# Second attention: VectorE takes the output product one slot behind TensorE, the add to X and its statistics in two later slots

## The chip, the cores and the metric

The kernel runs on one core of a Trainium2 chip. The metric is the device time of one execution in microseconds (us); the median of several executions counts. A core has TensorE (matmul, with weight loads beside it), VectorE, ScalarE, GpSimd, and SyncE, which here only issues DMAs. In the rows they are called PE (weight loads: PEld), DVE, ACT, POOL and SP. TensorE reads from SBUF and writes to PSUM, whose banks the other engines empty.

## The reference

The input x has 8 sequences of 256 rows of 256 numbers, and the context as many. Four blocks follow one another, each added to x: an attention over the context in which each position attends among its 16 heads, a quantised feed-forward block, a second attention, and eight experts of which each row takes one. The change is in the second attention, on the layer-normed rows, 16 heads of 16 numbers over the 256 positions of the same sequence:

```python
Q = proj(layernorm(x), Wq, bq); K = proj(ctx, Wk, bk); V = proj(ctx, Wv, bv)
scores = einsum('bhqd,bhkd->bhqk', Q, K) / sqrt(16)
out = einsum('bhqk,bhkd->bhqd', softmax(scores), V)
x = x + (concat(out) @ Wo.T + bo)
```

The experts then need the layernorm of the new x, that is, mean and variance of each row.

## The kernel before

X stays in SBUF for the whole kernel as 16 tiles of 128 rows. The second attention goes round by round, one sequence (v = 0 to 7, two tiles) to a round, and a round has 16 slots, one for each head h. Rounds 1 to 6 are a loop with two rounds to a pass; rounds 0 and 7 are written out. Every engine has its own list of instructions, which it works in the order written, and the engines meet through semaphores alone.

In slot h TensorE makes the scores of head h (L2201, two matmuls), which VectorE needs for the row maxima (`row_max`, L1657). Four heads behind, it makes the scores a second time, turned and with the maxima subtracted (`second_scores`, L2213 and L2215), for ScalarE's exponential (L1114); in every fourth slot it weighs the values of four heads (`weigh`, L2229). The scores of head h go to the bank that the maximum of head h-2 has read, so they wait for `max_done` of that head. In every fourth slot (h = 3, 7, 11, 15) VectorE splits the four maxima into two bf16 parts (`max_parts`, L1665 and L1667), TensorE turns them (`turn_maxima`, L2237), and VectorE copies the result back (L1692); the second scores of the next slots need it.

Between these, a plan written by hand (`PLAN`) puts side steps into the slots: for the sequence after this one the normalising, the projection and the splitting into parts; for the sequence before this one the turning back of the attention's result, and the output product. The side steps have two PSUM banks, and TensorE starts a step on a bank only when the step before on that bank has been emptied.

```python
PLAN = {1: ("turn z",), 3: ("project",), 5: ("back 0", "back 1"), 6: ("parts 4",), 7: ("turn out", "parts 5"),
        8: ("output",), 9: ("parts 6",), 10: ("parts 7",), 11: ("parts 0",), 12: ("parts 1",),
        13: ("parts 2",), 15: ("parts 3",)}
```

Parts 1, 3, 5 and 7 and the output share the bank that VectorE empties (copies of parts: L548); parts 0, 2, 4 and 6 go through the other bank and ScalarE. For "output", TensorE makes eight matmuls (L2175) in slot 8, and VectorE, in its slot 8, does three things in a row: it adds the bias out of PSUM (L1637, which frees the bank), adds the sum to X (L1641), and takes the statistics of the two new tiles (L1644, twice). Each of the three waits for the end of the one before.

The order of a slot on VectorE is: the maximum of the slot's head, then work of the plan, then in every fourth slot the copy of the turned maxima. The last round has no next sequence; in its place the first twelve tiles are normalised and turned for the experts' router (L1229, L2182, L2189). After it the last output product is made and taken by itself. SyncE stores tiles of X to DRAM when the add of the sixth and of the last sequence is done (L810 and L811).

Of the kernel before, what the change touches and what calls it, by code (L numbers as in the profile page):

```python
# [11 lines left out]
ALU = mybir.AluOpType  # L12
ACT = mybir.ActivationFunctionType
AX = mybir.AxisListType
ds = bass.ds
# [7 lines left out]
class Count:  # L23
# [11 lines left out]
    def wait(self):  # L35
        self.eng.wait_ge(self.sem, self.base + self.n)
# [39 lines left out]
def build(nc, A, out):  # L76
    x, ctx_in = A["x"], A["ctx_1024"]
    B, S, D = x.shape
# [15 lines left out]
    with es:  # L94
        def sb(name, shape, dt=F32):
            return es.enter_context(nc.sbuf_tensor(name, shape, dt))

        def sem(name):
            return es.enter_context(nc.semaphore(name))
# [6 lines left out]
        X = sb("X", [P, T, D])  # L106
# [4 lines left out]
        stats = sb("stats", [P, T, 6])  # L111
# [245 lines left out]
        HP = S // P  # L357
# [43 lines left out]
        yo = ok[1].rearrange("p a b -> p (a b)")[:, 0:512].rearrange("p (h d) -> p h d", h=HP)  # L401
# [25 lines left out]
        x3_done = sem("x3_done")  # L427
# [29 lines left out]
        def planned(h, before, after):  # L457

            return ([step for step in PLAN.get(h, ()) if (before if step in FINISH else after)]
                    + ([] if after else ROUTE.get(h, [])))  # L460
# [40 lines left out]
        before = sb("before", [P, P])  # L501
# [27 lines left out]
        xb = [om[k].rearrange("p a b -> p (a b)")[:, 0:D] for k in range(2)]  # L529
# [16 lines left out]
        def turned_copy(copy, par, m, k):  # L546

            return copy(stackT[par][m // 4][:, 4 * (m % 4):4 * (m % 4) + 4, :].rearrange("p h n -> p (h n)"),  # L548
                        side[k][0:NP6, :].bitcast(BF16))
# [648 lines left out]
        def _(dve):  # L1198
            st = Count(dve, dve_step)
# [32 lines left out]
            def x_tile(t):  # L1232
                return X[:, ds(t, 1), :].rearrange("p a d -> p (a d)")
# [224 lines left out]
            for cc in range(NCH):  # L1458
                dve.wait_ge(xm_ready, cc + 1)
                v = zT[:, :, cc * CH:cc * CH + CH]  # L1460
# [124 lines left out]
            def rest_parts(v, w, half=0, par=0):  # L1585
                dve.wait_ge(high_ready, HP * (v + 1)) if w == 0 else dve.wait_ge(k_high, v + 1)
                src = key_rows(par, half) if w else qkf[:, 0]
                dve.tensor_tensor(both[:, 32 * w:32 * w + 32, :], src.rearrange("p h (j d) -> p (h j) d", d=HD),
                                  stack[:, w, :, 2, :], ALU.subtract).then_inc(rest_ready, 1)

            def low_parts(v, w):
                dve.wait_ge((mid_ready, k_mid)[w], v + 1)
                dve.wait_ge(rest_ready, 2 * v + 2 - w)
                dve.tensor_tensor(parts(w, "low")[:, :, 0, :], both[:, 32 * w:32 * w + 32, :],  # L1594
                                  stack[:, w, :, 5, :], ALU.subtract).then_inc(low_ready, 1)
# [13 lines left out]
            def zs(b):  # L1609

                wait(dve, pe6, steps[0].now())
                for h in range(HP):
                    ins = dve.tensor_scalar(zz[:, h, :], x_tile(HP * b + h), mean[:, ds(HP * b + h, 1)],
                                            rstd[:, ds(HP * b + h, 1)], ALU.subtract, ALU.mult)
                ins.then_inc(zz_ready, 1)

            def side_step(step, v, par):

                k = BANK[step]
                n = steps[k].next()  # L1620
                if step == "project":

                    wait(dve, high_ready, HP * v)
                    dve.wait_ge(pe7, n)
                    dve.tensor_tensor(qkf[:, 0], side[1].rearrange("p (h d) -> p h d", h=HP),
                                      bqk[:, 0:1, :].broadcast_to((P, HP, D)), ALU.add).then_inc(ev7, 1)
                elif step in ("back 0", "back 1"):
                    dve.wait_ge(pe_side[k], n)
                    o = side[k].rearrange("p (h v) -> p h v", v=VW)
                    st.mark(dve.reciprocal(den[:, k, :], o[:, :, HD]))  # L1630
                    st.wait()
                    dve.tensor_tensor(on[:, k, :].rearrange("p (j d) -> p j d", d=HD), o[:, :, 0:HD],
                                      den[:, k, :].unsqueeze(2).broadcast_to((P, H, HD)), ALU.mult)\
                       .then_inc(ev_side[k], 1)
                elif step == "output":
                    dve.wait_ge(pe6, n)
                    dve.tensor_tensor(yo, side[0].rearrange("p (h d) -> p h d", h=HP),  # L1637
                                      bvo[:, 1:2, :].broadcast_to((P, HP, D)), ALU.add).then_inc(ev6, 1)
                    dve.wait_ge(ev6, n)
                    xb = X[:, ds(HP * (v - 2), HP), :]  # L1640
                    dve.tensor_tensor(xb, xb, yo, ALU.add).then_inc(x3_done, 1)  # L1641
                    dve.wait_ge(x3_done, v - 1)
                    for h in range(HP):
                        st.mark(dve.bn_stats(stats[:, ds(HP * (v - 2) + h, 1), :].rearrange("p a d -> p (a d)"),  # L1644
                                             x_tile(HP * (v - 2) + h)))
                elif step.startswith("logits"):
                    q = int(step[7:])
                    dve.wait_ge(pe6, n)
                    dve.tensor_tensor(lg[:, 2 * q:2 * q + 2, :], side[0][:, 0:2 * E].rearrange("p (t e) -> p t e", e=E),
                                      brB[:].unsqueeze(1).broadcast_to((P, 2, E)), ALU.add).then_inc(ev6, 1)  # L1650
                elif step.startswith("parts") and k == 0:
                    dve.wait_ge(pe6, n)
                    turned_copy(dve.tensor_copy, par, int(step[6:]), 0).then_inc(ev6, 1)

            def row_max(v, h):
                dve.wait_ge(s1_done, H * v + h + 1)
                dve.tensor_reduce(negm[:, :, h], s_bank[h % 2], AX.X, ALU.max, negate=True).then_inc(max_done, 1)  # L1657

            def max_parts(v, g):


                part = [nst[:, :, 32 * k + LAG * g:32 * k + LAG * (g + 1)] for k in range(2)]
                m = negm[:, :, LAG * g:LAG * (g + 1)]
                dve.wait_ge(max_done, H * v + LAG * (g + 1))
                st.mark(dve.tensor_copy(part[0], m))  # L1665
                st.wait()
                dve.tensor_tensor(part[1], m, part[0], ALU.subtract).then_inc(neg_ready, 1)  # L1667

            def route_row(t):
                normalise(t, Z[:, t, :]).then_inc(zr_ready, 1)  # L1670

            def round_(v, par, half, before=True, after=True):
                for h in range(H):
                    row_max(v, h)
                    if after and h == 0:
                        zs(v + 1)
                    if not after and h == 2:
                        norm_stats(6, 0, EARLY)
                    if not after and 2 < h < EARLY + 3:
                        route_row(h - 3)  # L1680
                    g = h // LAG
                    if h % LAG == LAG - 1:
                        max_parts(v, g)
                    todo = planned(h, before, after)
                    first = len(todo) - 1 if h % LAG == LAG - 1 else len(todo)
                    first = max(first, 0)
                    for step in todo[:first]:
                        side_step(step, v + 1, 1 - par)
                    if h % LAG == LAG - 1:

                        dve.wait_ge(neg_turned, NG * v + g + 1)
                        dve.tensor_copy(negT[g % 2], NEGB).then_inc(negt_ready, 1)  # L1692
                    for step in todo[first:]:
                        side_step(step, v + 1, 1 - par)
                    if after and h == 2:
                        rest_parts(v + 1, 1, half, 1 - par)
                    if after and h == 4:
                        low_parts(v + 1, 1)
                    if after and h == 5:
                        rest_parts(v + 1, 0)  # L1700
                    if after and h == 7:
                        low_parts(v + 1, 0)
# [17 lines left out]
            round_(B - 1, 1, 0, after=False)  # L1720
            for step in FINISH:
                side_step(step, B + 1, 1)


            norm_stats(7, EARLY, T)
# [24 lines left out]
            a, b = cum_a, cum_b  # L1750
            step = 1
            while step < T:
# [3 lines left out]
                a, b = b, a  # L1756
# [11 lines left out]
            a, b = n_cum, n_tmp  # L1768
            step = 1
            while step < E:  # L1770
# [3 lines left out]
                a, b = b, a  # L1774
# [601 lines left out]
```

## Time and profile before

| what | value |
|---|---|
| median of 3 runs | 803.76 us (803.51 to 804.77) |
| profiled execution, its own time | 804.43 us |
| its span, first to last instruction | 802.4 us |
| TensorE busy | 646.9 us (81%) |
| VectorE busy | 530.1 us (66%) |
| ScalarE busy | 418.2 us (52%) |
| GpSimd busy | 211.0 us (26%) |
| mean granted TensorE clock | 0.908 |

Busy shares are means over all four blocks and tell little of one of them. What a step is worth shows in the timeline of its own slots: an idle stretch is printed in brackets, with what ended it, and the stretch whose end everything later waits for is the one that counts. The granted clock is the share of its full 2.4 GHz that TensorE was given; 0.5 is 1.2 GHz.

### The profile page before, as it was taken

How to read it: one execution, taken by the hardware profiler on the slowest of the kernel's cores; microseconds unless marked ns; L12 is line 12 of the kernel's file. 1: busy time of each engine (PE TensorE's matmuls, PEld its weight loads, DVE VectorE, ACT ScalarE, POOL GpSimd, SP SyncE). 2: the span in 40 equal slices, each digit the busy share in tenths (PEclk: the TensorE clock that was granted, in tenths of full speed). 3: DMA queues.
4: the chain of work that ended last, by engine and by line, in shares of the span. 5: the costliest groups of instructions: out<-in, count | busy, mean ns of one | idle time of the engine just before them, and what ended most of it. 6: DMA issues, size and time to landing. Idle time of an engine off the chain costs nothing.

```text
span 802.4 us, 16284 instructions
## 1 busy us (share of the span) xinstructions
PE 646.9 (81%) x5592; PEld 489.3 (61%) x5593; DVE 530.1 (66%) x1167; ACT 418.2 (52%) x662; POOL 211.0 (26%) x247
## 2 busy tenths in 40 slices
PE   4479879885999957899478898888898794289996
PEld 4367757664444446688256666666666573279995
DVE  8778777677436999445457687786776643635553
ACT  7468767664348979533245565564555432012221
POOL 1362949000004840100221120120120000045662
PEclk9689999996999969999779999999999877579999
DMA  8740000001000010000500000000006122033320
GB/s 209 191 105 2 3 1 2 2 2 53 0 0 0 0 54 0 1 0 0 209 1 2 2 2 1 0 0 0 0 7 228 54 79 106 0 90 93 109 94 22
DMA packets 28566, 34.60 MB, mean 43 GB/s; under 512 B 6034, under 2 KB 23700, under 8 KB 28388
## 3 DMA queue, kind: packets, MB, share of 16 engines
q1 hardware_dynamic: 25572, 25.79, 10.9%
q0 software_dynamic: 2944, 8.13, 3.3%
q8 instruction: 33, 0.54, 0.3%
q14 instruction: 17, 0.14, 0.1%
HBM read 25.72 MB, written 7.47 MB: 41 GB/s over the span
## 4 chain that ended last, share of the span: by engine, by line
PE 56%; DVE 20%; ACT 11%; issue 6%; SPq 3%; DMA 2%; DVEq 1%; POOL 0%; ACTq 0%; POOLq 0%
PE PS L2048 6%; PE PS L2315 5%; PE PS L2116 5%; PE PS L2325 5%; PE PS L2229 4%; DVE negm L1657 3%; PE PS L2089 3%; PE PS L2213 2%; PE PS L2160 2%; PE PS L2201 2%; PE PS L1925 2%; PE PS L2215 2%; PE PS L2175 2%; DMA arena<-in_L_ffn_w_down_dram 2%; PE PS L2150 2%
## 5 line engine op out<-in xcount | busy, mean ns | idle before, releaser
L1657 DVE TENSOR_REDUCE negm<-PS 128x2 f32<-128x512 f32 x128 | 86.2, 684 | 11.6 <-PE PS L2201 10.9
L2048 PE MATMUL PS<-zT,wspace 128*128 (+1 forms) x192 | 84.4, 602 | 2.8 <-DVE zT L1461 2.8
L2213 PE MATMUL PS<-arena 96*128 96x256 bf16 x256 | 66.7, 285 | 2.5 <-ACT sig L1114 1.8
L1114 ACT ACTIVATE pt_more<-PS 128x512 f32<-128x512 f32 x64 | 38.3, 598 | 57.0 <-PE PS L2215 55.4
L2048 PEld LDWEIGHTS PS<-zT,wspace 128*128 128x128 f32 x192 | 37.0, 194 | 49.0 <-issue 40.6
L2215 PE MATMUL PS<-sig,select_row 96*128 96x256 bf16 x256 | 66.5, 285 | 0.0
L2201 PE MATMUL PS<-arena 96*128 96x256 bf16 x256 | 51.0, 283 | 7.7 <-DVE negm L1657 5.6
L889 ACT ACTIVATE sig<-PS 128x512 f32<-128x512 f32 x64 | 38.4, 600 | 35.8 <-PE PS L1977 35.7
L1313 DVE TENSOR_REDUCE neg<-PS 128x4 f32<-128x512 f32 x64 | 43.9, 686 | 16.5 <-PE PS L1945 16.0
L740 POOL DMA_INDIRECT arena<-rows_zx,row_src x23 | 24.9, 1081 | 109.2 <-DVE row_src L1824 102.5
L2160 PE MATMUL PS<-identb,zT 128*96 128x128 bf16 x512 | 42.0, 230 | 13.1 <-DVE zT L1594 6.8
L1465 DVE TENSOR_REDUCE amax<-arena (+1 forms) x48 | 32.7, 681 | 29.0 <-ACT arena L962 28.9
L675 POOL CAST zT<-arena 128x1536 bf16 (+1 forms) x8 | 11.8, 1471 | 141.4 <-DVE arena L548 141.3
L1176 ACT ACTIVATE wspace<-PS,b1T 128x128 f32<-128x128 f32 x46 | 14.4, 364 | 65.9 <-PE PS L2315 65.9
L2160 PEld LDWEIGHTS PS<-identb,zT 128*96 128x96 bf16 x512 | 38.3, 132 | 17.1 <-issue 12.0
L2315 PEld LDWEIGHTS PS<-work,arena 128*128 128x128 f32 x368 | 46.1, 198 | 3.1 <-ACT work L1170 2.0
L2315 PE MATMUL PS<-work,arena 128*128 128x128 f32 x368 | 46.7, 282 | 1.2 <-ACT work L1170 1.2
L962 ACT ACTIVATE arena<-PS,qs 128x512 f32 (+1 forms) x48 | 33.2, 692 | 27.3 <-PE PS L2048 24.8
L2116 PE MATMUL PS<-wspace,work 128*128 128x256 f32 x192 | 43.2, 388 | 4.0 <-DVE work L1564 4.0
L653 POOL TENSOR_SCALAR sig<-sig 128x512 f32<-128x512 f32 x24 | 15.5, 644 | 111.8 <-ACT sig L980 111.8
L1925 PE MATMUL PS<-identb,wspace 128*96 128x128 bf16 x352 | 27.0, 238 | 20.8 <-DVE wspace L1299 11.3
L2325 PE MATMUL PS<-arena,wspace 128*128 x184 | 43.4, 379 | 0.0
(300 smaller groups left out, 1677.7 us busy)
## 6 DMA issues: line engine op xcount, KB each, us to landing
arena<-in_L_ffn_W_dram SPq DMA_DIRECT2D x2, 4096.0 KB, 13.9
zT<-in_ctx_dram SPq DMA_DIRECT2D x4, 512.0 KB, 11.5
X<-in_x_dram SPq DMA_DIRECT2D x4, 512.0 KB, 11.8
rows_zx<-X SPq DMA_DIRECT2D x4, 512.0 KB, 4.1
rows_zx<-zT SPq DMA_DIRECT2D x4, 512.0 KB, 3.0
arena<-work SPq DMA_DIRECT2D x4, 400.0 KB
pt_more<-in_ctx_dram SPq DMA_DIRECT2D x1, 1024.0 KB, 5.5
zT<-in_ctx_dram SPq DMA_DIRECT2D x1, 1024.0 KB, 5.3
```

Of the source, the lines that this page charges most:

```text
L889: act.activation(prob[b % 4], PS[:, 2 + b % 2, :], ACT.Exp, scale=float(HD) ** -0.5).then_inc(a_exp, 1)
L1313: dve.tensor_reduce(neg0[:, m % 2, 4 * k:4 * k + 4], PS[:, b % 2, :].rearrange("p (c k) -> p c k", c=NC), AX.X, ALU.max, negate=True).then ...
L1657: dve.tensor_reduce(negm[:, :, h], s_bank[h % 2], AX.X, ALU.max, negate=True).then_inc(max_done, 1)
L1925: ins = pe.transpose(bank[:, P * h:P * h + P], part_buf[slot(u)][:, 8 * half + h].rearrange("p a d -> p (a d)"), identb[:])
L2048: ins = pe.matmul(PS[:, f, :], wT[:, k, P * f:P * f + P], zT[:, k, ds(cc * CH, CH)], start=(k == 0), stop=(k == KD - 1))
L2116: ins = pe.matmul(PS[:, 6 + par, 0:D], ok[par][:, f, :], downT[:, f, :], start=(f == 0), stop=(f == KF - 1))
L2160: ins = pe.transpose(bank[:, S * q + P * h:S * q + P * h + P], stack[:, m // 4, j, :, :].rearrange("p c d -> p (c d)"), identb[:])
L2201: ins = pe.matmul(s_bank[h % 2][:, q, :], stackT[par][0][:, h, P * q:P * q + P], stackT[par][1][:, h, :], start=True, stop=True)
L2213: pe.matmul(st_bank[h % 2][:, k, :], stackT[par][1][:, h, P * k:P * k + P], stackT[par][0][:, h, :], start=True, stop=False)
L2215: ins = pe.matmul(st_bank[h % 2][:, k, :], select_row[:, h, :], negT[h // LAG % 2], start=False, stop=True)
L2315: ins = pe.matmul(PS[:, 2 + 2 * (f // 2) + par, P * f:P * f + P], w1e[par][:, k, P * f:P * f + P], ezT[par][:, k, :], start=(k == 0), stop ...
L2325: ins = pe.matmul(PS[:, 6 + par, 0:D], hT[par][:, f, :], W2[:, ds(e * K1 + f, 1), :].rearrange("p a d -> p (a d)"), start=(f == 0), stop=( ...
```

## The change

VectorE's list alone is changed. The bias add of the output product moves from slot 8 to slot 9, behind that slot's maximum; the add to X moves to slot 10, behind the maximum of head 10; the statistics move to slot 12, behind the maximum of head 12 and ahead of the copy of parts 1. The wait for the bias add's own end stays right behind it, and the wait for the add to X moves with the statistics. For the piece after the last round the same instructions are called in the same order as before. TensorE's list is as it was.

```diff
                     dve.tensor_tensor(yo, side[0].rearrange("p (h d) -> p h d", h=HP),
                                       bvo[:, 1:2, :].broadcast_to((P, HP, D)), ALU.add).then_inc(ev6, 1)
                     dve.wait_ge(ev6, n)
-                    xb = X[:, ds(HP * (v - 2), HP), :]
-                    dve.tensor_tensor(xb, xb, yo, ALU.add).then_inc(x3_done, 1)
-                    dve.wait_ge(x3_done, v - 1)
-                    for h in range(HP):
-                        st.mark(dve.bn_stats(stats[:, ds(HP * (v - 2) + h, 1), :].rearrange("p a d -> p (a d)"),
-                                             x_tile(HP * (v - 2) + h)))
...
+            def add_output(b):
+
+                xb = X[:, ds(HP * b, HP), :]
+                dve.tensor_tensor(xb, xb, yo, ALU.add).then_inc(x3_done, 1)
+
+            def output_stats(b):
+                dve.wait_ge(x3_done, b + 1)
+                for h in range(HP):
+                    st.mark(dve.bn_stats(stats[:, ds(HP * b + h, 1), :].rearrange("p a d -> p (a d)"), x_tile(HP * b + h)))
...
-                    todo = planned(h, before, after)
+                    todo = [step for step in planned(h, before, after) if step != "output"]
+                    if before and h == 9:
+                        side_step("output", v + 1, 1 - par)
+                    if before and h == 10:
+                        add_output(v - 1)
+                    if before and h == 12:
+                        output_stats(v - 1)
...
             for step in FINISH:
                 side_step(step, B + 1, 1)
+            add_output(B - 1)
+            output_stats(B - 1)
```

## Rows read from the trace of the kernel before

**Rows 1.** The page: the chain that ended last, by engine.

```profile
PE 56%; DVE 20%; ACT 11%; issue 6%; SPq 3%; DMA 2%; DVEq 1%; POOL 0%; ACTq 0%; POOLq 0%
```

**Rows 2.** Windows from output product to output product: length, busy, clock, DMA.

```profile
451.83:483.04 31.21, 27.36 (x266) 20.04 (x265) 23.17 (x47) 17.16 (x27) 5.44 (x4) 0.95 0.00 1
483.04:514.15 31.11, 27.46 (x266) 19.84 (x265) 23.28 (x47) 17.16 (x27) 5.44 (x4) 0.95 0.00 1
514.15:543.81 29.66, 25.80 (x266) 19.34 (x265) 23.17 (x48) 17.16 (x27) 5.43 (x4) 1.00 0.00 0
543.81:575.03 31.22, 27.56 (x266) 20.19 (x265) 23.21 (x47) 17.16 (x27) 5.44 (x4) 0.95 0.00 0
575.03:606.25 31.22, 27.36 (x266) 19.86 (x265) 23.24 (x47) 17.16 (x27) 4.21 (x3) 0.95 0.17 55
```

**Rows 3.** Timeline of VectorE, slots 8 to 12 of one round.

```profile
514.15 0.69 DVE L1637 TENSOR_TENSOR work<-PS,bvo 128x512 f32<-128x512 f32 x1 [1.56 <-PE PS L2175]
515.01 0.69 DVE L1641 TENSOR_TENSOR X<-X,work 128x512 f32 x1 [0.17 <-DVE work L1637]
515.86 0.75 DVE L1644 BATCH_NORM_STATS2 stats<-X  x2 [0.15 <-DVE X L1641]
516.53 1.27 DVE L1657 TENSOR_REDUCE negm<-PS 128x2 f32<-128x512 f32 x2
517.72 0.68 DVE L548 COPY arena<-PS 96x1024 bf16<-96x1024 bf16 x1
518.32 0.68 DVE L1657 TENSOR_REDUCE negm<-PS 128x2 f32<-128x512 f32 x1
...
520.03 0.69 DVE L1657 TENSOR_REDUCE negm<-PS 128x2 f32<-128x512 f32 x1
522.02 0.69 DVE L548 COPY arena<-PS 96x1024 bf16<-96x1024 bf16 x1 [1.30 <-PE PS L2160]
```

**Rows 4.** Timeline of TensorE, slots 9 to 11 of the same round.

```profile
513.96 0.38 PE L2201 MATMUL PS<-arena 96*128 96x256 bf16 x2
...
515.72 0.61 PE L2160 MATMUL PS<-identb,zT 128*96 128x128 bf16 x8
517.26 0.39 PE L2201 MATMUL PS<-arena 96*128 96x256 bf16 x2 [0.93 <-DVE negm L1657]
...
517.93 0.61 PE L2160 MATMUL PS<-identb,zT 128*96 128x128 bf16 x8
519.46 0.31 PE L2237 MATMUL PS<-identb,nst 128*96 128x128 bf16 x2 [0.92 <-DVE nst L1667]
```

**Rows 5.** Windows around slot 12 of three rounds, columns as in rows 2.

```profile
519.50:523.00 3.50, 3.50 (x47) 2.61 (x48) 1.90 (x4) 1.52 (x4) 0.00 (x0) 1.00 0.00 0
546.00:549.50 3.50, 1.68 (x18) 1.32 (x18) 3.03 (x8) 2.03 (x4) 0.00 (x0) 1.00 0.00 0
549.50:553.00 3.50, 3.50 (x30) 2.04 (x29) 0.86 (x2) 0.57 (x2) 0.00 (x0) 0.53 0.00 0
...
611.70:615.20 3.50, 3.50 (x48) 2.60 (x48) 2.01 (x4) 1.52 (x4) 0.00 (x0) 1.00 0.95 313
```

**Rows 6.** Timeline of ScalarE, slot 9 of the round of rows 3.

```profile
515.38 1.00 ACT L548 COPY arena<-PS 96x1024 bf16<-96x1024 bf16 x1
```

**Rows 7.** Timeline of SyncE's queue.

```profile
607.82 0.47 SPq L811 DMA_DIRECT2D rows_zx<-X  x1
634.32 0.36 SPq L813 DMA_DIRECT2D rows_zx<-zT  x1
```

**Rows 8.** Timeline of TensorE in the last round.

```profile
635.54 0.31 PE L2237 MATMUL PS<-identb,nst 128*96 128x128 bf16 x2 [1.36 <-DVE nst L1667]
...
641.26 1.03 PE L2189 MATMUL PS<-Wr,wspace 128*128 128x8 f32 x8 [0.16 <-ACT wspace L1088]
```

**Rows 9.** Windows in the last round, columns as in rows 2.

```profile
634.00:636.00 2.00, 0.64 (x6) 0.25 (x4) 1.56 (x6) 0.85 (x2) 0.00 (x0) 1.00 0.37 132
636.00:638.00 2.00, 2.00 (x24) 1.33 (x24) 1.12 (x3) 0.35 (x1) 0.00 (x0) 1.00 1.00 343
```

## The prediction

> **What bounds the kernel now.** I read the chain of work that ended last first [rows 1]: TensorE holds 56% of it and VectorE 20%, so in the second attention the two take turns and what counts is where one waits for the other. The changed code runs once in each of seven rounds (six in the loop, and the last round) and once more at the end. The second view is the windows from one output product to the next [rows 2]. A round takes 31.11 to 31.22 us four times and 29.66 us once, with the same instructions. The short one has a granted clock of 1.00, the others 0.95. So two things are to be found in a round: which wait ends last in slots 8 to 12, and what the clock does there.
>
> The third view is VectorE in slots 8 to 12 of the short round [rows 3]. It sits idle for 1.56 us until the output product ends, and then has a queue of work without a gap: the bias add (514.15), its own wait, the add to X (515.01), the two statistics (515.86), the maxima of heads 9 and 10 (516.53), the copy of parts 7 (517.72), the maximum of head 11 (518.32). TensorE in the same slots [rows 4] waits twice for that queue: 0.93 us before the scores of head 11 (517.26), which need the maximum of head 9, and 0.92 us before the maxima are turned (519.46), which need that of head 11. The second wait ends last; everything later stands behind it on TensorE.
>
> The fourth view is the granted clock around these slots [rows 5]. In the short round it stays 1.00 behind the second wait. In the next round the same waits, with 1.68 us of TensorE work in 3.50 us, are followed by 0.53 from 549.50 on: TensorE at 1.2 GHz for the weighing, the second scores and parts 1 of slot 12. Four rounds of the six have such a fall, two have none (the round of 514 and the one that follows the output at 606.25, with 1.00 from 611.70 on). A round with a fall costs 31.19 - 29.66 = 1.53 us more (mean of the four less the short one) [rows 2].
>
> **The change, part by part.** No instruction is added or dropped on any engine; each engine works its list in the written order, so the pieces do move. VectorE's bias add goes from slot 8 to behind the maximum of head 9, the add to X behind that of head 10, the two statistics behind that of head 12. I lay this out on the short round with its own steps: an independent instruction starts 0.60 us after the one before it (517.72 to 518.32), and one that waits for VectorE's own result 0.86 us after it (514.15 to 515.01) [rows 3].
>
> The scores of head 9 end at 513.96 + 0.38 = 514.34 [rows 4]; their maximum can start 0.03 later as the bias add did after its product, at 514.37, in time in which VectorE now waits or adds. Then: bias add at 514.97, ending at 514.97 + 0.69 = 515.66; maximum of head 10 at 514.97 + 0.86 = 515.83 (the wait for the bias add's own end stays, and now holds this maximum, the X add and all behind them); add to X 516.43; parts 7 copy 517.03; maximum of head 11 at 517.63, where it was 518.32. That is **0.69 us earlier**, and so is the turning of the maxima: 518.77 for 519.46.
>
> Costs taken at nothing, and what hides them:
> - TensorE's parts 7 needs the bank that the bias add frees. It starts at 515.72 now [rows 4]; the bank comes free at 515.66. Cover is only 0.06 us less the signal. If the add came 0.2 us later, parts 7 would too, but its copy waits for VectorE until 517.03 anyway, so the path moves only when parts 7 is over 0.7 us late (it ends 0.61 us after its start).
> - The scores of head 11 lose their wait of 0.93 us. Parts 0 behind them would then start at about 516.83, 1.10 us before the 517.93 of now; it needs ScalarE's copy of parts 6, which ends at 515.38 + 1.00 = 516.38 [rows 6]. Free.
> - The statistics, 0.75 us for the two, come after the maximum of head 12, which starts at 520.03; the next work there, the copy of parts 1, waits 1.30 us for TensorE and starts at 522.02 [rows 3]. Statistics from 520.63 to 521.38 fit with 0.6 us to spare. Without that cover they would cost 0.67 us a round, all of the gain.
> - SyncE's store of X for the first tiles waits for the add of batch 5 and would be issued about 2 us later than 607.82. The next entry of its queue goes out at 634.32, on other work [rows 7]. Free.
> - The last round has wider slots on TensorE. Its only wait from the output product to the logits is 0.16 us on ScalarE [rows 8], so nothing is gained; VectorE does the same work in time that is not waited for. The piece at the end is in the same order as before. Both zero.
>
> So the chain gains 6 x 0.69 = 4.1 us. Bounds: nothing, if VectorE's own waits grow by as much; or 6 x 0.93 = 5.6 us, if the first wait too were all on the path. I take 4.1, since every step has its row.
>
> Now the clock. TensorE's idle in these slots goes from 0.93 + 0.92 = 1.85 us in two pieces to one piece: parts 0 would end at 516.83 + 0.61 = 517.44 and the turning start at 518.77, so 1.33 us. No row shows that layout in this place. From below: no falls, -4 x 1.53 = -6.1 us. From above: a fall in all six rounds, +2 x 1.53 = +3.1 us. The nearest row is in the last round: TensorE idles 1.36 us in one piece before it turns maxima at 635.54 [rows 8], and the clock stays at 1.00 across 634 to 638 [rows 9]. It is one row, but nearly the same wait in the same place of a slot; and even 1.85 us brought no fall in two rounds of six. I take no falls, -6.1 us.
>
> The Trainium skill (TensorE: Matmul & The Clock Gate, "HAM oscillation — how this bites in real kernels") ties the loss of the clock to single idle gaps of some microseconds. Here the trace shows falls after two waits of under 1 us each. By the page these waits are not the cause, and the falls would stay when they shrink: the chain's gain alone. That is the second case below.
>
> **Sum.** The profiled execution took 804.43 us, its span 802.4. 804.43 - 4.1 - 6.1 = 794.2. It lies 0.67 above the median of 803.76; against the median that is **793.6 us**. The whole shift, 10.2 us, reaches the last round and the expert stage unchanged in order; their falls of the clock may move, for which I allow 1.5 us either way.
>
> **The rivals.**
> - *The falls stay.* Chain gain as above, but the clock still falls in about four rounds, since something else than these two waits brings it: 803.76 - 4.1 = 799.7 us. For it: two rounds with the same waits differ, so the waits alone do not decide. Against it: every fall inside the loop comes right behind these waits, none elsewhere in a round. With half of the falls it would be 796.6.
> - *A wait takes the place of the one removed.* The bias add is held by the maximum of head 9, or the loop's bookkeeping between the moved pieces eats the 0.69 us, and the turning comes at the same time; falls as now: 803.8 us, no change. For it: VectorE has no gap but its own waits between 514.15 and 519.00. Against it: the maximum of head 9 lies in idle time and the statistics leave the stretch.
> - *Slower.* The chain does not shorten (from the start of the maximum of head 9 to that of head 11 VectorE takes 518.32 - 514.37 = 3.95 us or more, 0.69 over the 3.26 of my sum), but TensorE, no longer held at head 11, runs ahead and idles 1.85 us or more in one piece before the turning. One long piece brings the fall each round: six falls for four, +3.1 us, 806.8 us. It decides from the point where that idle piece passes the 1.36 us that kept the clock.
>
> **How the numbers follow.** Full gain without falls, 793.6 us: 0.60 (0.03 of it with a gain in the last stages beyond the allowance). Falls stay in some or all of the four rounds, 796 to 800 us: 0.24. No change: 0.08. Slower: 0.08. The likeliest case alone spans 791.8 to 795.4 (1.5 for the late stages and 0.3 of step error). The range takes in the second case, up to 800.2, which leaves out the last two cases and the tail below. A measurement of this kernel tells 0.2%, some 1.6 us, from no change: faster 0.84, same 0.08, slower 0.08.
>
> **What the profile after would show.** Right: the bias add starts about 0.6 us after the maximum of head 9; the scores of head 11 wait for nothing; the turning in slot 11 comes 4.6 us after the output product ends, where it was 519.46 - 514.15 = 5.3; the statistics lie between the maximum of head 12 and the copy of parts 1, with an idle rest; output products stand 29.0 us apart at a granted clock of 1.00. Wrong: windows of 30.5 us with 0.95 (the falls stay); parts 7 or parts 1 waiting for VectorE longer than now; the turning waiting 1.8 us in one piece. What would make the prediction wrong above all is the clock: it carries 6.1 of the 10.2 us.

## The result, and the profile after

The changed kernel took 792.38 us in the median of 4 executions (788.24 to 793.35), the kernel before 803.63. The ratio is 0.985, with a 95% interval of 0.9811 to 0.9888: faster, and clear of the 0.2%. On the 803.76 us of the prediction that is 791.7 us, 0.1 us under the lower end of the range; the forecast was 793.6. Six more executions in a later job had a median of 795.94 us (792.41 to 799.07), all ten together 793.25 us. So the middle of the forecast was met, and what was not foreseen is how far executions of this kernel lie apart.

The windows from one output product to the next, after (the output product is now L2187, the maxima L1661; columns as in rows 2):

```profile
449.87:478.80 28.93, 25.66 (x266) 19.23 (x265) 23.08 (x48) 17.16 (x27) 5.43 (x4) 1.00 0.01 2
478.80:507.71 28.91, 25.83 (x267) 19.27 (x266) 23.15 (x48) 17.16 (x27) 5.43 (x4) 1.00 0.00 1
...
565.54:594.46 28.92, 25.66 (x266) 19.24 (x265) 23.08 (x48) 17.16 (x27) 4.21 (x3) 1.00 0.10 34
```

All five are 28.9 us long at a granted clock of 1.00, where [rows 2] has 31.2 us with 0.95 four times and 29.66 us once. The timeline of VectorE in slots 9 to 12, after:

```profile
509.86 0.69 DVE L1661 TENSOR_REDUCE negm<-PS 128x2 f32<-128x512 f32 x1 [1.78 <-PE PS L2213]
510.46 0.68 DVE L1637 TENSOR_TENSOR work<-PS,bvo 128x512 f32<-128x512 f32 x1
511.27 0.69 DVE L1661 TENSOR_REDUCE negm<-PS 128x2 f32<-128x512 f32 x1
511.88 0.68 DVE L1652 TENSOR_TENSOR X<-X,work 128x512 f32 x1
512.48 0.68 DVE L548 COPY arena<-PS 96x1024 bf16<-96x1024 bf16 x1
513.08 0.68 DVE L1661 TENSOR_REDUCE negm<-PS 128x2 f32<-128x512 f32 x1
...
515.40 0.74 DVE L1657 BATCH_NORM_STATS2 stats<-X  x2
516.78 0.69 DVE L548 COPY arena<-PS 96x1024 bf16<-96x1024 bf16 x1 [0.64 <-PE PS L2172]
```

The order is that of the prediction. The maximum of head 11 starts 513.08 - 509.86 = 3.22 us after that of head 9 (3.26 worked out), and the statistics lie in the idle time ahead of the copy of parts 1, of which 0.64 us are left. The timeline of TensorE in the same slots has one wait where [rows 4] has two:

```profile
507.71 1.89 PE L2187 MATMUL PS<-attnT,work 128*128 128x256 f32 x8
...
511.20 0.65 PE L2172 MATMUL PS<-identb,zT 128*96 128x128 bf16 x8
511.69 0.38 PE L2213 MATMUL PS<-arena 96*128 96x256 bf16 x2
...
514.22 0.31 PE L2249 MATMUL PS<-identb,nst 128*96 128x128 bf16 x2 [1.26 <-DVE nst L1671]
```

Parts 7 and the scores of head 11 wait for nothing; the turning waits 1.26 us in one piece, 514.22 - 509.60 = 4.62 us after the output product ends. SyncE's store is issued at 599.35, and the next entry of its queue goes out at 622.96: as hidden as in [rows 7].

Where the 11.3 us between the two spans (802.4 and 791.1) come from: 9.83 from the five distances between output products (154.42 and 144.59), 1.44 from the sixth product to the end (198.08 and 196.64), 0.03 ahead of the first. Of the 9.83, 5 x 0.73 are the shorter round and the rest, 6.2, four falls of the clock that are gone. Of the 1.44, 0.73 are the shorter sixth round, and 0.7 are left for the late stages.

### The profile page after: what moved, and what is told of

It reads as the page before. It is cut to its first block, busy times and chain, and to the rows that moved or that the text cites. A ratio compares the mean times of both kernels' runs of the same rounds, so it can differ in the third digit from the quotient of the medians.

```text
span 791.1 us, 16285 instructions
## 1 busy us (share of the span) xinstructions
PE 637.4 (81%) x5592; PEld 483.6 (61%) x5593; DVE 530.2 (67%) x1167; ACT 417.8 (53%) x662; POOL 210.4 (27%) x247
## 4 chain that ended last, share of the span: by engine, by line
PE 56%; DVE 22%; ACT 12%; issue 8%; DMA 0%; POOL 0%; DVEq 0%; ACTq 0%; POOLq 0%
PE PS L2060 6%; PE PS L2327 6%; PE PS L2128 6%; PE PS L2337 5%; PE PS L2241 4%; PE PS L2213 2%; PE PS L2225 2%; PE PS L2172 2%; PE PS L1937 2%; DVE negm L1661 2%; PE PS L2227 2%; PE PS L2187 2%; DVE neg L1313 2%; PE PS L2162 2%; PE PS L2000 2%
## 5 line engine op out<-in xcount | busy, mean ns | idle before, releaser
L1661 DVE TENSOR_REDUCE negm<-PS 128x2 f32<-128x512 f32 x128 | 86.9, 686 | 24.0 <-PE PS L2213 22.8
L2225 PE MATMUL PS<-arena 96*128 96x256 bf16 x256 | 64.5, 278 | 2.7 <-ACT sig L1114 1.8
L2227 PE MATMUL PS<-sig,select_row 96*128 96x256 bf16 x256 | 64.1, 277 | 0.0
L2213 PE MATMUL PS<-arena 96*128 96x256 bf16 x256 | 50.0, 278 | 2.1 <-DVE arena L548 1.8
L2327 PEld LDWEIGHTS PS<-work,arena 128*128 128x128 f32 x368 | 47.8, 204 | 3.1 <-ACT work L1170 2.0
L2327 PE MATMUL PS<-work,arena 128*128 128x128 f32 x368 | 48.5, 288 | 1.2 <-ACT work L1170 1.2
L2128 PEld LDWEIGHTS PS<-wspace,work 128*128 128x128 f32 x192 | 38.5, 201 | 9.9 <-DVE work L1564 4.1
```

The lines of the kernel that those rows point to most:

```text
L2128: ins = pe.matmul(PS[:, 6 + par, 0:D], ok[par][:, f, :], downT[:, f, :], start=(f == 0), stop=(f == KF - 1))
L2213: ins = pe.matmul(s_bank[h % 2][:, q, :], stackT[par][0][:, h, P * q:P * q + P], stackT[par][1][:, h, :], start=True, stop=True)
L2225: pe.matmul(st_bank[h % 2][:, k, :], stackT[par][1][:, h, P * k:P * k + P], stackT[par][0][:, h, :], start=True, stop=False)
L2227: ins = pe.matmul(st_bank[h % 2][:, k, :], select_row[:, h, :], negT[h // LAG % 2], start=False, stop=True)
L2327: ins = pe.matmul(PS[:, 2 + 2 * (f // 2) + par, P * f:P * f + P], w1e[par][:, k, P * f:P * f + P], ezT[par][:, k, :], start=(k == 0), stop ...
```

## The experiments

**Only TensorE's second wait filled.** VectorE's list is that of the kernel before; six matmuls that nothing reads are put ahead of the turning.

```diff
+                    if before and h == 11:
+                        pe.wait_ge(e_done, H * v + 7)
+                        for k in range(6):
+                            pe.matmul(st_bank[0][:, k % 2, :], stackT[par][1][:, 8, P * (k % 2):P * (k % 2) + P],
+                                      stackT[par][0][:, 8, :], start=True, stop=True)
                     if h % LAG == LAG - 1:
                         turn_maxima(v, h // LAG)
```

> The kernel before, with six extra matmuls on TensorE in slot 11 of rounds 1 to 7, ahead of the turning of the maxima; they write a bank of the second scores that the next slot overwrites, and nothing reads them. VectorE's work and every wait stay as before; only TensorE's second wait (0.92 us) is filled for about 0.65 us. Theory (the falls of the clock in slot 12 follow TensorE's idle time in slots 10 and 11): no fall in the loop, output products 29.7 us apart at a granted clock of 1.00, about 797.5 us with 1.5 either way for the late stages. Rival (the falls come from something else): about four of six rounds still take 31.2 us, 803.6 us.

Measured: 800.62 us against 802.55, ratio 0.998 (0.9959 to 1.0001). The timeline of TensorE (the extra matmuls are L2255) and two windows, from the fourth product to the fifth and from the last product but one to the last:

```profile
516.28 0.39 PE L2201 MATMUL PS<-arena 96*128 96x256 bf16 x2 [0.94 <-DVE negm L1657]
516.94 0.61 PE L2160 MATMUL PS<-identb,zT 128*96 128x128 bf16 x8
517.39 0.82 PE L2255 MATMUL PS<-arena 96*128 96x256 bf16 x6
518.47 0.31 PE L2237 MATMUL PS<-identb,nst 128*96 128x128 bf16 x2 [0.26 <-DVE nst L1667]
```

```profile
540.89:570.50 29.61, 26.61 (x273) 19.84 (x272) 23.20 (x48) 17.16 (x27) 5.42 (x4) 1.00 0.00 0
...
632.35:670.23 37.88, 33.69 (x211) 25.31 (x209) 11.91 (x33) 12.34 (x22) 0.00 (x0) 0.68 0.23 78
```

With 0.66 us of the idle filled, no distance has a fall: all five are 29.6 us, the length of the undisturbed round of before. So the falls follow these waits, and a fall costs what was worked out. But the sum did not come: 1.9 us faster, not 6, and the interval just takes in no change. The last distance of this profile took 37.88 us, at a mean clock of 0.68, where it was 31.15 before. Whether the extra matmuls do that was asked of a second profile.

> The kernel before with the six extra matmuls in slot 11, once more, for its late stages. Theory (the 37.9 us between the last two output products of its first profile belong to where the falls landed in that execution): the loop again at 29.6 us without falls, the last distance another one, 29 to 34 us. Rival (the extra matmuls themselves cost the last round): again about 38 us.

Measured, one execution of 800.38 us (one of the kernel before in the same job took 797.88): the loop is again 29.6 us and 1.00, and the last distance is this:

```profile
629.88:662.12 32.24, 28.03 (x211) 19.80 (x209) 11.89 (x33) 12.26 (x22) 0.00 (x0) 0.78 0.26 91
```

So the 37.88 us do not come with the edit each time, and a last distance of 36 us also occurs in a profile of the kernel before, without extra matmuls (at the end of this section). Whether the filling lengthens the late stages on average is not shown.

**The statistics put back.** Bias add and add to X moved as in the change, statistics right behind the add to X.

```diff
                     if before and h == 10:
                         add_output(v - 1)
-                    if before and h == 12:
                         output_stats(v - 1)
```

> The changed kernel with the two statistics put back right behind the add to X, in slot 10; bias add in slot 9 and add to X in slot 10 stay moved. Theory (the gain is the statistics leaving the stretch ahead of the maximum of head 11, and idle time brings the falls): the turning comes 0.9 us later than in the changed kernel, TensorE idles 2.1 to 2.2 us in one piece, falls come back in most rounds: 31.3 us apart with a fall, 29.8 without; 801 to 805 us. Rival (moving the two adds behind the maxima is what pays): 29 us apart, no falls, 792 to 794 us.

> The changed kernel with the statistics back in slot 10, once more. Theory (a wait of 2 us in one piece brings falls in some rounds, by their place in time): some distances at 31.3 us, some at 29.8, in another order than in the first profile. Rival (falls in every round in most executions, as the median of 809 us suggests): all five at 31.2 us or more.

Measured: 809.38 us against 802.55, ratio 1.0086 (1.0061 to 1.0111): slower than the kernel before. TensorE's wait ahead of the turning in the first profile, and the distances in the second (one execution, 812.05 us):

```profile
518.59 0.31 PE L2248 MATMUL PS<-identb,nst 128*96 128x128 bf16 x2 [2.15 <-DVE nst L1671]
```

```profile
450.09:481.48 31.39, 27.23 (x266) 19.80 (x265) 23.23 (x48) 17.16 (x27) 5.43 (x4) 0.95 0.01 2
481.48:511.31 29.83, 25.82 (x267) 19.25 (x265) 23.25 (x48) 17.15 (x27) 5.41 (x4) 1.00 0.00 1
511.31:542.72 31.41, 27.25 (x267) 19.97 (x266) 23.17 (x48) 17.16 (x27) 5.43 (x4) 0.95 0.00 0
542.72:573.94 31.22, 27.25 (x267) 19.70 (x265) 23.27 (x48) 17.16 (x27) 5.42 (x4) 0.95 0.00 0
573.94:603.77 29.83, 25.66 (x267) 19.24 (x265) 23.18 (x48) 17.15 (x27) 4.20 (x3) 1.00 0.10 34
```

Moving the adds alone is no gain: a round without a fall takes 29.83 us against the 29.65 of before, and the falls are back, two in the first profile and three in the second. The time is 4 us above what was expected; the profiled executions, 805.05 and 812.05 us, differ by 7, and as much lies between their times from the sixth product to the end (199.4 and 206.3 us). This has the long idle piece of the prediction's slower rival, 2.15 us, and it is slower; but a fall does not come in each round, as that rival had it. There are falls in five of ten distances here, and in nine of fifteen in the three profiles of the kernel before. What makes the median 6.8 us longer is open: the undisturbed round explains 6 x 0.18 us, and the 206.3 us behind the loop are of one profile.

**The statistics alone.**

```diff
-                    if before and h == 9:
+                    if before and h == 8:
                         side_step("output", v + 1, 1 - par)
-                    if before and h == 10:
                         add_output(v - 1)
```

> The kernel before with only the two statistics moved to slot 12; bias add and add to X stay in slot 8. Theory (the statistics alone carry the gain, the move of the adds gives a little back): the turning 0.92 us earlier than in the kernel before and 0.2 earlier than in the changed one, output products 28.7 us apart, no falls, 790 to 793 us. Rival (all three moves are needed, since the add to X still stands ahead of the maximum of head 9): 29.3 us or more apart, 796 us or more.

Measured: 792.55 us, ratio 0.9867 (0.9818 to 0.9917), and the distances are 28.7 us:

```profile
478.67:507.39 28.72, 25.96 (x266) 19.36 (x265) 23.11 (x48) 17.16 (x27) 5.41 (x4) 1.00 0.00 1
507.39:536.15 28.76, 25.80 (x267) 19.34 (x266) 23.09 (x48) 17.16 (x27) 5.42 (x4) 1.00 0.00 0
```

One of the three moves does all of it; the other two give back 0.18 us a round. The time cannot tell these kernels apart, the loop can. Where the 0.18 us come from shows in VectorE's timeline of this version:

```profile
509.32 0.69 DVE L1637 TENSOR_TENSOR work<-PS,bvo 128x512 f32<-128x512 f32 x1 [1.56 <-PE PS L2186]
510.18 0.69 DVE L1652 TENSOR_TENSOR X<-X,work 128x512 f32 x1 [0.17 <-DVE work L1637]
...
512.58 0.68 DVE L1661 TENSOR_REDUCE negm<-PS 128x2 f32<-128x512 f32 x1
```

The queue up to the maximum of head 11 is as long as in the changed kernel (512.58 - 509.32 = 3.26 us for 3.22), but it starts with the bias add, 0.04 us after the output product ends at 509.28. In the changed kernel it starts with the maximum of head 9, whose scores TensorE makes after the product, 0.26 us after the product's end (509.86 - 509.60).

**More work taken out of the stretch.** Bias add back in slot 8 without its wait, add to X and one of the statistics in slot 12, the other in slot 15 behind the split of the maxima.

```diff
-                    if before and h == 9:
+                    if before and h == 8:
                         side_step("output", v + 1, 1 - par)
-                    if before and h == 10:
+                    if before and h == 12:
                         add_output(v - 1)
-                    if before and h == 12:
-                        output_stats(v - 1)
+                        output_stats(v - 1, (0,))
+                    if before and h == 15:
+                        output_stats(v - 1, (1,))
...
             def add_output(b):
+                dve.wait_ge(ev6, steps[0].now())
```

> Bias add in slot 8 without its wait, add to X and the first statistics in slot 12, the second statistics in slot 15 behind the split of the maxima, where VectorE waits 0.4 us for TensorE. Theory (what stands in VectorE's queue between the output product and the maximum of head 11 sets the turning, step by step): the turning 0.67 us earlier than in the changed kernel, TensorE's idle about 0.6 us, output products 28.3 us apart, 787 to 790 us. Rival (something else than VectorE's queue is next, or the work piled into slots 12 and 15 costs as much): 28.9 us apart or more, 792 us or more.

> The version with bias add in slot 8, add to X and first statistics in slot 12, second statistics in slot 15, once more. Theory (its loop is 3.7 us shorter than the changed kernel's, and the equal medians of before were chance in the late stages): 3 to 4 us below the changed kernel of the same job. Rival (the late stages give back what the loop gained): the same time as the changed kernel.

> The changed kernel once more, nothing edited. Theory (inside the loop it is always the same, and the spread of its times comes from where the falls of the clock land ahead of the loop and in the stages behind it): output products again 28.9 us apart without a fall; the time from the sixth output product to the end differs from the 196.6 us of the first profile by up to 4 us; times between 788 and 797 us. Rival (the loop itself differs from execution to execution): some of the five distances differ from 28.9 us by 1 us or more.

The loop came as worked out, in all five distances of both profiles (two of the first):

```profile
480.10:508.38 28.28, 25.79 (x267) 19.32 (x265) 23.32 (x48) 17.16 (x27) 5.43 (x4) 1.00 0.00 1
508.38:536.69 28.31, 25.63 (x266) 19.30 (x265) 23.27 (x48) 17.16 (x27) 5.43 (x4) 1.00 0.00 0
```

TensorE's wait ahead of the turning is 0.68 us. The times: 792.45 us in the first job (4 executions), where the changed kernel had 792.38 in its own; in the second 791.15 us (6 executions; 788.82 without the longest, 796.63) beside 795.94 us of the changed kernel on the same chip. In that job the intervals against the kernel before do not meet (0.9795 to 0.9869 and 0.9878 to 0.9940); in the first jobs they lie on each other. Over both, again without the longest, the means are 790.7 and 794.0 us, 3.2 apart, where six rounds of 0.62 us make 3.7; with executions of either kernel 9 to 11 us apart at the extremes, that agrees but does not measure it. The changed kernel's own second profile says where they differ. Its loop is the same to 0.03 us; from the sixth output product to the end it took 5.1 us longer than in the first profile:

```profile
536.00:564.90 28.90, 25.83 (x267) 19.27 (x266) 23.13 (x48) 17.16 (x27) 5.43 (x4) 1.00 0.00 0
593.79:626.37 32.58, 24.70 (x239) 17.75 (x237) 21.80 (x58) 16.25 (x25) 0.00 (x0) 0.90 0.42 138
626.37:659.42 33.05, 28.95 (x204) 20.74 (x203) 11.94 (x33) 12.26 (x22) 0.00 (x0) 0.72 0.24 89
659.42:795.50 136.08, 102.57 (x650) 94.10 (x650) 65.14 (x186) 23.03 (x73) 52.41 (x46) 0.81 0.22 68
```

These are, after one distance of the loop, the sixth to the seventh product, the seventh to the last, and from there to the end. In the first profile of the same kernel:

```profile
594.46:626.10 31.64, 23.75 (x238) 17.11 (x237) 21.75 (x58) 16.25 (x25) 0.00 (x0) 0.95 0.43 143
626.10:654.98 28.88, 24.23 (x204) 17.67 (x203) 11.86 (x33) 12.15 (x22) 0.00 (x0) 0.92 0.28 101
654.98:791.10 136.12, 102.70 (x650) 94.16 (x650) 65.18 (x186) 23.03 (x73) 52.31 (x46) 0.81 0.23 68
```

The busy time of VectorE and ScalarE is the same in both; what differs is the clock, 0.92 and 0.72 in the middle row, and 4.2 of the 5.1 us lie there. In the first profile of the kernel before the same three stretches were:

```profile
604.32:637.45 33.13, 24.68 (x238) 17.68 (x237) 21.88 (x58) 16.25 (x25) 0.00 (x0) 0.90 0.41 136
637.45:668.60 31.15, 26.85 (x205) 19.67 (x203) 11.79 (x33) 12.27 (x22) 0.00 (x0) 0.84 0.26 94
668.60:802.40 133.80, 100.21 (x650) 91.80 (x650) 65.14 (x186) 23.08 (x73) 52.58 (x46) 0.85 0.22 69
```

From this to the first profile of the changed kernel they move by -1.5, -2.3 and +2.3 us. So the 1.44 us of the comparison above is what is left of larger shifts.

**The experts' start at full clock.** The changed kernel, and the version above, with matmuls that nothing reads in two waits of TensorE.

```diff
+            for k in range(28):
+                pe.matmul(PS[:, 4, 0:P], before[:], ones[:], start=True, stop=True)
             pe.wait_ge(places_ready, 1)
...
             ins.then_inc(rows_done, 1)
+            for k in range(16):
+                pe.matmul(PS[:, 4, 0:P], before[:], ones[:], start=True, stop=True)
```

> The changed kernel with idle matmuls on TensorE in two waits ahead of the experts: 28 of 128x128 f32 while VectorE works out the rows' places, 16 while the first rows are gathered; nothing reads what they write. Theory (the late stages lose time to the lower clock at the experts' start, by an amount that differs from execution to execution): the experts start at a clock of 1.00, from the last output product to the end 131 to 133 us where it was 136.1, and 1 to 4 us less in all with less spread. Rival (the experts' start is held by the gathering DMAs, not by the clock): no change, or later by the matmuls.

> The version with the work spread over slots 8, 12 and 15, and the idle matmuls ahead of the experts. Theory (loop and late stages are independent): below the changed kernel by the sum of both, 5 to 7 us, 785 to 788 us. Rival (the late stages give back what the loop gains): the same as the changed kernel with the idle matmuls alone.

Measured: 790.81 us (ratio 0.9849, 0.9822 to 0.9876) and 788.45 us (ratio 0.9808, 0.9776 to 0.9839), beside 795.94 us of the changed kernel. The experts' first 11.9 us, in the changed kernel's second profile and in the changed kernel with the extra matmuls, with its end below:

```profile
696.10:708.00 11.90, 10.67 (x48) 9.69 (x49) 3.46 (x8) 2.14 (x7) 2.29 (x3) 0.58 0.26 81
```

```profile
695.30:707.20 11.90, 10.43 (x74) 9.58 (x75) 5.52 (x13) 3.03 (x10) 4.42 (x5) 1.00 0.26 90
...
659.17:790.90 131.73, 109.40 (x738) 101.34 (x738) 65.15 (x186) 23.04 (x73) 52.26 (x46) 0.90 0.22 70
```

The same stretch, which has none of the extra matmuls in it, holds 74 for 48, and the time from the last product to the end is 131.73 us for 136.1. That saving of 4.4 us is against a long end: in the twelve profiles without extra matmuls the end takes 132.6 to 136.3 us (133.80 in the kernel before), in the two with them 131.7 and 132.1. Times of the first version are 788.6 to 792.9 us, closer together than those of the changed kernel (792.4 to 799.1); those of the second are not (782.4 to 792.4). The second has the lowest median of the study, 788.45 us, but its interval overlaps that of the first version, and its times overlap those of the spread version without extra matmuls. That the two gains add up is not shown.

**The kernel before, twice more.**

> The kernel before, nothing edited, for a second profile. Theory (the falls in the loop are its rule): three or four of the five distances between output products are 31.2 us, the others 29.65. Rival (the first profile had more falls than most executions, and the 6.1 us of the sum were too much): two or fewer of the five at 31.2 us.

> The kernel before, nothing edited, for a third profile; as for the second: three or four of five distances at 31.2 us by the theory, two or fewer by the rival.

Measured: 804.93 and 802.89 us, one execution each; the third execution of this job is the one of 797.88 us, without a profile. The third profile is like the first, four distances of 31.2 us and one of 29.65. The second has one fall in the loop, and still the longest time of the three profiles, since it lost the most behind it. Its distances, the time from the sixth product to the end, and the last distance within it:

```profile
449.02:478.68 29.66, 25.80 (x267) 19.35 (x266) 23.18 (x48) 17.16 (x27) 5.42 (x4) 1.00 0.01 2
478.68:508.28 29.60, 25.95 (x267) 19.36 (x265) 23.20 (x48) 17.16 (x27) 5.41 (x4) 1.00 0.00 1
508.28:539.50 31.22, 27.36 (x266) 19.85 (x265) 23.23 (x48) 17.16 (x27) 5.42 (x4) 0.95 0.00 0
539.50:569.11 29.61, 25.96 (x267) 19.36 (x266) 23.20 (x48) 17.16 (x27) 5.42 (x4) 1.00 0.00 0
569.11:598.76 29.65, 25.79 (x266) 19.34 (x265) 23.17 (x48) 17.16 (x27) 4.20 (x3) 1.00 0.10 33
598.76:803.00 204.24, 158.43 (x1090) 133.94 (x1088) 98.96 (x277) 51.60 (x119) 52.24 (x46) 0.81 0.25 82
631.11:667.07 35.96, 31.96 (x205) 22.68 (x203) 11.95 (x33) 12.27 (x22) 0.00 (x0) 0.65 0.22 81
```

204.2 us to the end, where the other two profiles of this kernel have 198.1 and 197.9. The rival of this experiment holds for one of three profiles.

## Why the prediction was right, and where it was not

- **The chain.** Right in each step: 0.73 us a round (29.65 to 28.92), worked out as 0.69; the step behind the bias add's own wait is 0.81 us, not 0.86. Six rounds make 4.4 us for 4.1. The parts of the change are not equal: the statistics alone make it 0.9, and the two adds give 0.18 back, because VectorE's queue now begins with a maximum whose scores come 0.22 us later than the bias add could start. The prediction has this start in its sum (514.37 for 514.15), but takes it as lying in idle time, and did not price the moves one by one.
- **The falls in the loop.** The cause is shown. Filling the wait ends them without touching VectorE, a longer wait brings them back, and with 1.26 us in one piece none came in either profile of the changed kernel. TensorE's idle time in slots 10 and 11 was 0.68, 0.92, 1.20 and 1.26 us in the kernels without a fall in the loop (the spread version, the statistics alone, the filling, the change), and 1.85 and 2.15 us in the two with falls. The size was taken from one profile: four falls, 6.1 us. Three profiles have four, one and four, three in the mean, so about 4.6 us.
- **The Trainium skill's rule.** The Trainium skill (TensorE: Matmul & The Clock Gate, "HAM oscillation — how this bites in real kernels") looks at single long gaps, and by it the falls would have stayed, for 799.7 us. The runs differ: falls came behind two waits of 0.93 and 0.92 us, and filling 0.66 us of the second ended them. The Trainium skill's next section on the same page, "A second HAM failure mode: psum-queue depth-cycling", names short idles between groups of matmuls as another cause. That is nearer to these traces, though their waits are for VectorE's maxima.
- **The step that failed** is the allowance for the late stages: "their falls of the clock may move, for which I allow 1.5 us either way". The mechanism of that term is right, its size is not. From its sixth output product to its end the changed kernel took 196.6 and 201.7 us, the kernel before 198.1, 204.2 and 197.9. That is 5.1 and 6.3 us between executions of one kernel, about twice the 3 us that the allowance spans, and most of it lies in the last distance (28.9 and 33.1 us, and 31.2, 36.0 and 31.2). The stages ahead of the loop, for which the sum has no term, vary as well: the first output product starts at 448.9 to 452.0 us over all profiles. The lower end of 791.8 stood on the allowance. That the first four executions (788.24 to 793.35) came out 0.1 us below it, and the next six (792.41 to 799.07) with a median above the forecast, fits the short and the long late stages of their two profiles and is chance as far as the runs show; the other executions have no profile. With 3 us either way the range would have begun at 790.3.
- **The sum.** In the two profiles that are compared it came almost as written: 4.4 us for 4.1 from the chain, 6.2 for 6.1 from the falls, and 0.7 behind, which is within the allowance by luck, as its parts moved by more. But 9.0 us would follow from the three profiles of before (three falls of 1.53 and six rounds of 0.73); the medians of all executions, 802.59 us of 31 in these comparisons and 793.25 of 10, are 9.3 apart. The first comparison's 11.3 holds some luck of the late stages.
- **The rivals.** The slower one did not come. With the statistics in slot 10 its idle piece exists (2.15 us) and the kernel is 0.86% slower, but without the fall in each round that the rival rests on. The falls that stay were ruled out by the filling. The exchange of one wait for another was ruled out by the turning, which comes 0.7 us earlier.
- **Open:** whether an execution with few falls in the loop loses more behind it, as the second profile of before does and as the filling's gain of 1.9 us for 6 suggests. The version with the statistics in slot 10 speaks against it, with three falls in the loop and 206.3 us behind it. These cases are no rule, and no run here set the place of the falls in time.

## What to carry to other kernels

Where two engines hand work to and fro in slots, list what stands in the later engine's queue between the event and the wait that ends last, and move out what nobody waits for; here it was two statistics, 0.75 us together, and moving more than that was worth less or cost something. Price a stall of TensorE with the clock it may cost behind it: 0.7 us of shorter wait brought 1.5 us more in each round that had a fall. Take the spread of a term from several profiles before a range is built on it: one profile shows one placement of the falls.

## What was not expected of the hardware

- The granted clock fell to 0.5, which is 1.2 GHz, behind two waits of 0.9 us in four of five distances of one execution and in one of five of another, with the same instructions.
- Executions of one kernel lie 11 us apart (788.2 to 799.1 for the changed kernel). Its two profiles have the same busy time of VectorE and ScalarE, and the last distance ran at a mean clock of 0.72 in one and 0.92 in the other.
- Work that nothing reads paid: with 44 matmuls in waits the experts' first 11.9 us ran at a granted clock of 1.00, which is 2.4 GHz, for 0.58, and the end took 131.7 us, where it took 132.6 to 136.3 without them.
